# A wait of SyncE's DMA queue placed ahead of the first attention's output weights in a two-layer decoder

## The diff under test

SyncE waits, after it has issued the mask's transfer and ahead of that of `aw`, until the semaphore `a_v` is 1. TensorE's first value product raises it (`values` in the code above). The transfers and their order stay as they are.

```diff
             sp.dma_start(WV[:, :], t["wv"]).then_inc(S["a_wv_in"], 16)
             sp.dma_start(WQK[:, 4 * P:], t["wqk"][:, 4 * P:]).then_inc(S["a_wqk2_in"], 16)
             sp.dma_start(mk8[:, :], t["mask"]).then_inc(S["a_wqk2_in"], 16)
+            sp.wait_ge(S["a_v"], 1)
             load("aw")
             sp.dma_start(xw[:, wkv:wkq], t["xw"][:, wkv:wkq]).then_inc(loaded["xw"], 16)
             sp.dma_start(W1R[:, :], t["w1"]).then_inc(S["w1_in"], 16)
             sp.dma_start(W3R[:, :], t["w3"]).then_inc(S["w3_in"], 16)
             load("cw")
```

## The program it belongs to

```python
x = x + L0_attn(ln(x))            # 16 heads of 64
x = x + L0_xattn(ctx, ln(x), mask)
x = x + L0_ffn(ln(x))             # 8 experts of 256, top 2; weights w1, w3, w2
x = x + L1_attn(ln(x))            # 1 head of 128
x = x + L1_xattn(ln(x), ctx)      # 16 heads of 8
x = x + L1_ffn(ln(x))             # 16 experts of 128, top 8, and a shared one

def L0_attn(y):
    q, k, v = y @ Wq / 8, y @ Wk, y @ Wv
    out = softmax(q @ k.T) @ v    # by head
    return out.swapaxes(-1, -2).reshape(B, N, E * H) @ Wp + bp
```

## The kernel as it stood

| what | value |
|---|---|
| measured, median of 3 (range) | 176.88 us (176.72 to 176.92) |
| the profiled execution's own time | 177.34 us |
| its span, slowest core (core 0) | 175.5 us |
| spans of cores 0 to 7 | 175.5, 172.7, 174.3, 173.0, 174.4, 172.6, 174.8, 172.8 us |
| granted TensorE clock of core 0, mean | 1.000 |
| TensorE busy | 161.3 us (92%) |
| VectorE, ScalarE, GpSimd busy | 109.4, 100.3, 78.1 us |

### Profiler output for the unedited kernel

One profiled execution on the slowest core, in us unless ns is written; L12 is line 12 of the kernel. 1 busy time (PEld: TensorE's weight loads), 2 busy tenths in 40 slices (PEclk: granted clock), 3 DMA queues, 4 the chain that ended last, 5 costly groups with the idle time before them and its releaser, 6 DMA issues.

```text
span 175.5 us, 3323 instructions; the slowest of 8 cores (172.6 to 175.5 us)
## 1 busy us (share of the span) xinstructions
PE 161.3 (92%) x1180; PEld 117.4 (67%) x1180; DVE 109.4 (62%) x309; ACT 100.3 (57%) x243; POOL 78.1 (45%) x146
## 2 busy tenths in 40 slices
PE   6679899998999999989999988999999999999992
PEld 2257666776765656649999556646666646699991
DVE  1616767766714587558954754599898223676675
ACT  2328596666933448476984454836776862563330
POOL 2301696866995539517910303399930000142240
PEclk9999999999999999999999999999999999999999
DMA  5799978930000000000000430000000000000001
GB/s 118 115 367 364 313 269 272 334 123 16 0 0 4 0 0 0 4 0 0 0 4 4 111 143 4 0 0 0 0 4 0 0 4 0 0 0 6 0 0 30
DMA packets 3139, 11.44 MB, mean 65 GB/s; under 512 B 338, under 2 KB 1619, under 8 KB 2356
## 3 DMA queue, kind: packets, MB, share of 16 engines
q1 hardware_dynamic: 3124, 11.24, 20.2%
HBM read 11.11 MB, written 0.13 MB: 64 GB/s over the span
## 4 chain that ended last, share of the span: by engine, by line
PE 62%; ACT 12%; DVE 12%; DMA 5%; issue 4%; POOL 2%; SPq 1%; DVEq 0%; ACTq 0%
PE PS L251 58%; DMA a_wqk<-in_wqk 5%; ACT a_probs L1025 5%; DVE e_max L1686 3%; DVE a_negmax L1324 2%; ACT b_probs L1109 2%; DVE a_qk_low L1292 2%; PE PS L560 1%; ACT a_probsT L1033 1%; ACT e_probsT L1238 1%; ACT a_qk_high L1018 1%; POOL a_probs L430 1%; PE PS L503 1%; PE PS L708 1%; POOL b_inv_norms L393 1%
## 5 line engine op out<-in xcount | busy, mean ns | idle before, releaser
L393 POOL TENSOR_TENSOR rstd<-bn_mean_var,minus_half 128x2 f32<-128x2 f32 (+1 forms) x6 | 4.5, 757 | 44.7 <-DVE bn_mean_var L1264 43.9
L251 PE MATMUL PS<-ones_for_clock 128*128 128x512 bf16 x82 | 22.6, 408 | 1.4 <-POOL ones_for_clock L416 1.4
L1238 ACT ACTIVATE e_probsT<-PS 128x512 f32<-128x512 f32 x32 | 17.6, 599 | 6.3 <-PE PS L251 5.4
L1686 DVE TENSOR_REDUCE e_max<-PS 128x2 f32<-128x1024 f32 x16 | 18.9, 1218 | 1.7 <-PE PS L251 1.7
L1025 ACT ACTIVATE a_probs<-PS,a_negmax 128x256 f32<-128x256 f32 x32 | 14.8, 474 | 8.3 <-DVE a_negmax L1324 8.3
L1504 DVE SCALAR_TENSOR_TENSOR pack_start<-PS,router,pack_start 128x128 f32<-128x128 f32 x50 | 14.3, 344 | 5.0 <-PE PS L251 5.0
L430 POOL TENSOR_SCALAR a_probs<-a_probs,a_recip 128x256 f32<-128x256 f32 x32 | 14.9, 483 | 5.3 <-DVE a_recip L1336 5.2
L251 PEld LDWEIGHTS PS<-ones_for_clock 128*128 128x128 bf16 x82 | 7.8, 103 | 11.9 <-issue 5.7
L488 POOL TENSOR_TENSOR hidden<-silu,up 128x256 f32<-128x256 f32 x9 | 6.6, 736 | 14.4 <-ACT silu L1162 14.4
L251 PEld LDWEIGHTS PS<-e_q_with_max,e_k_stacked 128*128 128x128 f32 x64 | 9.4, 188 | 4.8 <-ACT e_probsT L1238 3.6
L251 PE MATMUL PS<-e_q_with_max,e_k_stacked 128*128 128x256 f32 x64 | 12.6, 303 | 0.0
(11 more groups left out here) (256 smaller groups left out, 425.3 us busy)
## 6 DMA issues: line engine op xcount, KB each, us to landing
c_w<-in_w SPq DMA_DIRECT2D x2, 1024.0 KB, 14.6
pack_fw<-in_fw SPq DMA_DIRECT2D x1, 1104.0 KB, 12.3
f_gate<-in_fg SPq DMA_DIRECT2D x1, 1088.0 KB, 14.3
f_up<-in_fu SPq DMA_DIRECT2D x1, 1088.0 KB, 5.0
pack_cw<-in_cw SPq DMA_DIRECT2D x1, 1028.0 KB, 18.6
pack_ew<-in_ew SPq DMA_DIRECT2D x1, 838.0 KB
a_wqk<-in_wqk SPq DMA_DIRECT2D x1, 768.0 KB
pack_aw<-in_aw SPq DMA_DIRECT2D x1, 768.0 KB, 11.6
```

The source lines that it names most:

```text
L251: return mm_(o, l, r, start=first, stop=last)
L1238: A(PTE[k][:, 2 * j * N:(2 * j + 2) * N], pb(turned_bank(u)), ACT.Exp, scale=1.0 / math.sqrt(EY)).then_inc(S["e_exp"], 1)
L1686: V.tensor_reduce(ME[g % 2][:, :].rearrange("p (t j) -> p t j", j=JY)[:, :, j:j + 1], PS[:, k % 2 * 1024:(k % 2 + 1) * 1024].rearrange("p ...
```

## On the chip

Run time went up by 4.5%.

| | before | after |
|---|---|---|
| median of 4 runs, lowest to highest | 176.90 us, 176.72 to 178.79 | 185.54 us, 185.14 to 186.03 |
| ratio, 95% interval | 1 | 1.045, 1.0388 to 1.0512 |
| the profiled execution's own time | 177.34 us | 186.03 us |
| its span, slowest core | 175.5 us (core 0) | 184.2 us (core 3) |

The change makes the kernel 4.5% slower by the ratio, and 8.6 us between the medians, where 2.3 us were forecast. The ratio leaves out the run of 185.14 us, in which the cores of one die were over 1% longer by their median than those of the other; the medians hold all runs. One size given ahead of the prediction was wrong: the third part of the query and key weights has 768 KB, not 512. No term of the sum used it.

The account below looks back on a forecast made before the run. Around the change TensorE was taken as busy almost without a gap, all inputs on one SyncE queue. w1 3.3 us late, less 0.2 and 0.5 slack, loses 2.6; less 0.3 credit gives +2.3 us: 179.2 us, range 177.0 to 181.2.

Parts of the forecast that it names:

- the sum: Over the first attention: w1 3.3 us late, less about 0.2 and 0.5 to spare, less 0.3 credited, giving +2.3 us.
- the hold bites through w1 and GpSimd's split: First attention: only w1 lacks time among held transfers; GpSimd takes its splits between softmax scalings, so 2.6 us are lost.
- the hold ends at about 15.9 us: SyncE's queue: it goes on when the first value product is finished, just behind 15.34 us in the trace.
- the landing of w1: SyncE's queue: 1.97 MB at 313 to 367 GB/s from about 17.9 us, landing estimated at 25.0, 3.3 us late.
- The issue of w1: SyncE's queue: begins 2.12 us behind that of the output weights, as before, so at about 18.0 us.
- Slack of 0.7 us: At the turning of probabilities: TensorE has about 0.2 us to spare, VectorE's next maximum about 0.5 more.
- The credit of 0.3 us: Second pair's weights, for which TensorE waits 0.63 us until 10.83, may land earlier with less queued; 0.3 us gained.
- The rival by which the time would fall: Early weights land over 2 us earlier, hold ends sooner, w1 costs under 1 us: 175.9 us; chance of faster 0.15.
- the 7.0 that the prediction allowed: SyncE's queue: w1 from its issue at about 18.0 us to its estimated landing at 25.0.

## Review

### Why the prediction was wrong

The main cause of the 8.6 us: in each pair of neighbouring cores one is late, and on these late cores w1, the first expert weight, lands 7.6 to 8.2 us behind the moment at which GpSimd's first split wants it (1.4 us on core 0 before). GpSimd's stream is in order, and the scalings of the softmax behind that split hold up TensorE, 5.9 us on the slowest core; its clock then falls to the lower level and takes 1.7 more. Another 1.3 us come before, from early weights that were late on that core. With w1 alone issued ahead of the hold the kernel took 176.79 us, as before the change (ratio 1.0001); with w1 held but its splits moved behind later heads, 177.07 us.

- That the hold bites through w1 and GpSimd's split, and through no other transfer, was right. The output weights, issued 9.5 us later in the kernel with w1 alone ahead, were not missed.
- That the hold ends at about 15.9 us was right for three of the four late cores (15.61 to 16.02) and too early for the slowest (17.69). There the second pair's weights came so late that TensorE stood 2.98 us, and the clock was at half until about 14.5 us. From the matmul behind that wait to the value product it took 6.03 us, for 4.51 on core 0.
- **The step that failed first is the landing of w1**, put at 25.0 us, 3.3 late. From the end of the hold that was 9.1 us, by the bytes of the output weights, a small weight and w1 at 313 to 367 GB/s and a small lag. On the four late cores it took 11.3 to 12.1 us, and the split began at 27.1 to 29.0 us. With w3 and the rest held until w1 had landed it took 9.6 to 10.1 us, the split began at 25.1 to 25.3 us, and the kernel took 182.80 us. So most of the miss, 1.3 to 1.7 us on the mean, is transfers issued behind w1 that move beside it, its own core's or those of the neighbour, and 0.5 to 1.0 us is left over with them held. The sum had counted only what stood ahead, at rates of slices before 22 us; with the change core 0 moved 272 GB/s from 18 us to the landing. On the slowest core the later end of the hold adds another 1.8 us. The Trainium skill, page "DMA: Bandwidth & Descriptors", section "Queues, rings and completion order", says that each DMA engine takes descriptors in ring order, but a later one may finish first, and that completion is not first in, first out over the engines. The trace agrees as far as it goes: on core 0 some 2.6 MB had moved between 18 us and w1's landing at 27.7, where 1.97 MB were due, and before 18 us little had (8 GB/s from 15 to 18 us).
- The issue of w1 was put 2.12 us behind that of the output weights, as before; it came 0.87 us behind it (17.69 and 18.56 us on core 3). This error ran the other way and saved nothing, since w1 took that much longer.
- **The step that was missing is the clock.** The prediction took every matmul at the speed of before. A gap of 6 us left TensorE at a granted clock of 0.50 for some 6 us, about 4 of them at work, and the stretch from the turning of head 2 to the scores of pair 3 took 4.82 us for 3.10. With 24 idle matmuls in the gap the clock stayed at 1.00, that stretch took 3.21 us, and the kernel 182.54. The Trainium skill, page "TensorE: Matmul & The Clock Gate", section "HAM oscillation — how this bites in real kernels", describes a wait for a DMA behind which the next matmuls start at the low clock. Here TensorE waits for GpSimd, and GpSimd for the DMA; the granted clock of 0.50 from 29 to 35 us agrees.
- Slack of 0.7 us was subtracted, 0.2 on TensorE and 0.5 on VectorE. Between core 0 before and core 3 after, the split starts 7.35 us later and the turning 7.21, so 0.14 of the first was there; of the second some 0.2, as the instants add up to 8.93 us for a span 8.7 us longer.
- The credit of 0.3 us for early weights that land sooner is not borne out. On core 0 TensorE waited 1.95 us in all for the first two pairs' weights (2.64 before) and its value product came 0.73 us earlier, but core 3 waited 2.98 us, and the time is that of the slowest. The rival by which the time would fall failed too: with w1 ahead and all else held, the early microseconds were free of some 4.5 MB that had been issued there before, and the time did not move.
- One core was taken for all. Before, two neighbouring cores differed by 1.5 to 2.8 us at the value product. After, the one of the two that was released first had w1 6.3 to 7.4 us behind its issue, close to the 7.0 that the prediction allowed, and the late one 10.5 to 11.2 us.

What stays open is the early stretch at the low clock on the slowest core, about 1.5 us. The kernel before has a core with a mean clock of 0.990 or less in 3 of 19 runs, the changed kernel in all four (0.969 to 0.972 in the slowest core), but there the gap at 25 to 31 us lowers it as well; with w1's splits moved back 4 of 10 runs show it, with w1 ahead none of 10. Whether an idle queue makes the early weights late more often was not tried. Open is also whether w1 is delayed by its own core's later transfers or by the neighbour's.

### What to carry to other kernels

Before transfers are held back, list for each the first instruction that waits for it, in which engine's stream it stands, and what stands behind it there: here one preparatory split of a weight that TensorE first reads at 78.3 us, over 50 us later, blocked the softmax. Hold only what has slack by its landing time, and take that time from landings in the trace, with what is issued behind it, not from bytes alone. A new gap in TensorE is to be priced twice, once as the gap and once as the work behind it at half clock, and a shorter gap need not make the second price smaller.

### What the runs showed that was not expected

- Transfers issued behind another on the same queue delayed it: w1 took 11.2 us to its first use on core 0 with w3 and the rest right behind it, and 9.2 us with them held on all cores.
- The low clock also came behind short gaps, and can cost more there. Of the early cores with the change, core 7 stood 2.76 us, then worked at 0.50 from 24 to 29 us, and took 5.37 us from the turning to the scores, for 3.22 on core 2, which kept the full clock:

```profile
23.98 2.02 PE L561 MATMUL PS<-pack_start,a_probs 128*128 128x128 f32 x8 [2.76 <-POOL a_probs L431]
...
29.35 0.58 PE L251 MATMUL PS<-a_qk_high 64*128 64x256 f32 x2
```

- The length of the gap does not tell alone whether the clock falls. A wait of 2.01 us left it at 1.00 (core 0 before), one of 2.98 us was followed by 0.50 (core 3 after), and of two early cores that both stood 1.71 us, core 2 kept 1.00 and core 4 was at 0.50 from 25 to 28 us.
- In each pair of neighbouring cores one gets its early weights first, releases its hold first, and has w1 first: 21.00 us on core 2 and 29.03 on core 3. A hold that waits for an event of the core itself turned their distance of 3.9 us at the value product (12.77 against 16.64) into 8.0 us at the split; before, with a distance of 1.5 us there, it was 0.6 us at the split (19.41 against 20.00).
- The issue of `aw` took SyncE 0.36 us on every core after the hold. Before, it took 0.36 us on four cores and 0.70 to 1.60 us on the others (0.99 on core 0). It won nothing.
